# Attention of 16 heads: two groups of four heads share the rows of their products, the maxima are written in place, and the first routing is spread over sequences 5 to 14

### Which function is being tuned?

```python
x = x + L0_attn(layernorm(x))       # softmax over an axis of length 1
x = x + L0_ffn(layernorm(x))        # a gated scan of 32 steps
x = x + L1_attn(layernorm(x))       # below
x = x + L1_ffn(layernorm(x))        # 64 experts, best 8 of 4 of 8 groups, and a shared one

def L1_attn(x):                     # 16 heads of 8
    q, k = heads(x @ Wq) + pos, heads(x @ Wk) + pos
    v = heads(x @ Wv)
    scores = einsum('bhqd,bhkd->bhqk', q, k) * 128 ** -0.5
    scores = where(causal_mask, -max, scores)
    out = einsum('bhqk,bhkd->bhqd', softmax(scores, -1), v)
    return out.reshape(B, S, 128) @ Wo

def gate(x):                        # the routing, per chunk of 512 rows
    scores = sigmoid(x @ gate_w.T)
    # two best of each group of 8 -> 4 best groups -> 8 best experts -> normalised weights * 2.5
```

### What does the change do?

- The heads are dealt to the groups anew: groups 0 and 1 (and 2 and 3) now hold neighbouring heads, and the value columns of an odd group start 16 columns earlier, so its 8 values and its sum land in the upper 16 of the 32 output rows. The odd group's product is added onto the even group's, in the same 32 rows.
- The copy of the product, its two transposes, the reciprocal and the multiplication run once for two groups, behind the odd one; each reciprocal has 16 columns in place of 8 and each multiplication 128 in place of 64.
- The maxima are written straight into the operand of the transposing matmul (every 32nd column, two buffers in turn). The instruction that negated them is gone; the rows of the keys that were 1.0 are -1.0.
- The routing of the first chunk spans sequences 5 to 14 in place of 7 to 14; its TensorE steps stand in even groups alone, and the odd groups wait until their results have been used. Sequences 1 to 4 run in the loop.

```diff
--- before.py
+++ after.py
@@ -52,12 +52,12 @@
         "compare": 16, "ties": 16, "rank": 18, "reach": 19, "best": 20, "replace": 21, "replace_more": 22,
         "chosen": 23, "masked": 23, "sum": 25, "weights": 26, "turn_weights": 28}
 AHEAD = 5
-EXPLICIT = 7
-FIRST = {"stats": 0, "variance": 1, "rstd": 1, "norm0": 3, "norm1": 4, "turn0": 5, "high0": 5, "low0": 5, "logits0": 7,
-         "exp0": 7, "turn_exp0": 8, "plus0": 8, "turn1": 9, "high1": 9, "invert0": 9, "low1": 9, "logits1": 11,
-         "exp1": 11, "turn_exp1": 12, "plus1": 12, "invert1": 13, "biased": 14, "pairs": 15, "fours": 16, "groups": 17,
-         "compare": 18, "ties": 19, "rank": 20, "reach": 21, "best": 22, "replace": 23, "replace_more": 24,
-         "chosen": 25, "masked": 26, "sum": 27, "weights": 28, "turn_weights": 29}
+EXPLICIT = 5
+FIRST = {"stats": 0, "variance": 2, "rstd": 2, "norm0": 4, "norm1": 5, "turn0": 6, "high0": 6, "low0": 6, "logits0": 8,
+         "exp0": 8, "turn_exp0": 10, "plus0": 10, "invert0": 11, "turn1": 12, "high1": 12, "low1": 12, "logits1": 14,
+         "exp1": 14, "turn_exp1": 16, "plus1": 16, "invert1": 17, "biased": 18, "pairs": 19, "fours": 21, "groups": 22,
+         "compare": 24, "ties": 25, "rank": 26, "reach": 27, "best": 28, "replace": 30, "replace_more": 31,
+         "chosen": 32, "masked": 33, "sum": 35, "weights": 36, "turn_weights": 38}
 SLOTS = 4
 
 C_ID, C_POS, C_QLO, C_KLO, C_TRI, C_SUM, C_END = 0, 128, 640, 641, 642, 706, 722
@@ -129,12 +129,12 @@
         COLS = sb("COLS", [P, 3 * B])
         BUF = sb("BUF", [P, 3072])
         ROT = sb("ROT", [P, 1024])
-        VP = sb("VP", [P, 2 * 2 * HEADS * 32])
+        VPS = sb("VPS", [P, 16 + 2 * 2 * HEADS * 32])
+        VP = VPS[:, 16:]
         US = sb("US", [P, S])
-        RD = sb("RD", [P, 2 * 4])
+        RD = sb("RD", [P, 2 * 8])
         NOTE = sb("NOTE", [P, 1])
         GLANCE = sb("GLANCE", [P, 1])
-        MX = sb("MX", [P, 2 * 4])
         PRX = sb("PRX", [P, 1024], F32R)
         PRY = sb("PRY", [P, 1024], F32R)
         PRS = sb("PRS", [P, 512], F32R)
@@ -150,7 +150,6 @@
             W = sb_early("W", [P, 15 * 128])
             WQK = [[sb_early(f"W{m}S{part}", [P, P], F32R) for part in "hl"] for m in "qk"]
             HL0 = sb_early("HL0", [P, 1536], F32R)
-            M2T = sb_early("M2T", [P, S], F32R)
             OHS, OH2, OT = sb_early("OHS", [P, 4 * D]), sb_early("OH2", [P, 2 * D]), sb_early("OT", [P, S])
         WDL = sb("WDL", [P, UNITS * 128], F32R)
         WDH = sb("WDH", [P, UNITS * 128], F32R)
@@ -203,8 +202,8 @@
         t_norm, t_tr, t_hi, t_lo, v_mm, v_cp = (sem(n) for n in ("t_norm", "t_tr", "t_hi", "t_lo", "v_mm", "v_cp"))
         k_set, m_zero, v_set, pos_cp = (sem(n) for n in ("k_set", "m_zero", "v_set", "pos_cp"))
         km = [sem(f"km{g}") for g in range(GROUPS)]
-        qk_mm, qk_pos, qk_hi, qk_lo, s_mm, s_max, m_neg, m_tr, q_shift = (
-            sem(n) for n in ("qk_mm", "qk_pos", "qk_hi", "qk_lo", "s_mm", "s_max", "m_neg", "m_tr", "q_shift"))
+        qk_mm, qk_pos, qk_hi, qk_lo, s_mm, s_max, m_tr, q_shift = (
+            sem(n) for n in ("qk_mm", "qk_pos", "qk_hi", "qk_lo", "s_mm", "s_max", "m_tr", "q_shift"))
         st_mm, prob, masked, pv_mm, u_cp, u_tr, u_rec, o_norm = (
             sem(n) for n in ("st_mm", "prob", "masked", "pv_mm", "u_cp", "u_tr", "u_rec", "o_norm"))
         first_mask = sem("first_mask")
@@ -236,7 +235,7 @@
         QS = [KQ[g][:, 1024:1280] for g in range(GROUPS)]
         Q2 = [YHI[:, 3328 + p * 256:3584 + p * 256] for p in range(2)]
         MTP = PS[:, 1024:1280]
-        M2 = M2T[:, :]
+        M2 = [PRS[:, p * S:(p + 1) * S] for p in range(2)]
         QKF = [ROT[:, p * 512:(p + 1) * 512] for p in range(2)]
         PR = [BUF[:, p * 1536:(p + 1) * 1536] for p in range(2)]
         VPB = [VP[:, p * 1024:(p + 1) * 1024].rearrange("p (t h c) -> p t h c", t=2, c=32) for p in range(2)]
@@ -253,10 +252,17 @@
         CST = [COLS[:, n * B:(n + 1) * B] for n in range(3)]
         XV = X[:, :].rearrange("p (t d) -> p t d", d=D)
 
+        def head(gr, j):
+            return 8 * (gr // 2) + 2 * j + gr % 2
+
+        def value_columns(par, t, h):
+            at = par * 1024 + t * 512 + h * 32 + 16 * (1 - h % 2)
+            return VPS[:, at:at + 32]
+
         def spread_head(gr, j, par):
             return (KQ[gr][32 * j + 8:32 * j + 32, :].bitcast(F32)
                     .rearrange("p (n c) -> p n c", c=256)[:, j:5:4 - j, :],
-                    HL[par][32 * gr + 8 * j:32 * gr + 8 * j + 8, :].bitcast(F32))
+                    HL[par][HD * head(gr, j):HD * head(gr, j) + HD, :].bitcast(F32))
 
         def x_bank(b):
 
@@ -440,10 +446,10 @@
             pool.wait_ge(gu_split, 1)
             g.tensor_tensor(GUS[1], GUS[2], GUS[0], ALU.subtract).then_inc(gu_split, 1)
 
-            g.memset(M2.bitcast(F32), 0.0).then_inc(m_zero, 1)
+            g.memset(PRS[:, :].bitcast(F32), 0.0).then_inc(m_zero, 1)
 
             def clear_values():
-                g.memset(VP[:, :], 0.0).then_inc(v_set, 1)
+                g.memset(VPS[:, :], 0.0).then_inc(v_set, 1)
                 pool.wait_ge(v_set, 1)
                 for p in range(2):
                     g.memset(VPB[p][:, :, :, HD:HD + 1], 1.0).then_inc(v_set, 1)
@@ -453,7 +459,7 @@
                 g.memset(KQ[gr].bitcast(F32), 0.0).then_inc(k_set, 1)
                 pool.wait_ge(k_set, 5 * gr + 1)
                 for j in range(4):
-                    g.memset(KM[gr][32 * j:32 * j + 1, j * 256:(j + 1) * 256].bitcast(F32), 1.0).then_inc(k_set, 1)
+                    g.memset(KM[gr][32 * j:32 * j + 1, j * 256:(j + 1) * 256].bitcast(F32), -1.0).then_inc(k_set, 1)
                 pool.wait_ge(k_set, 5 * (gr + 1))
 
             def rstd_tiles(k, variances, cols):
@@ -659,9 +665,8 @@
                                  QKF[par][:, (1 - m) * 256:(2 - m) * 256].unsqueeze(1).broadcast_to([P, 2, 256]),
                                  ACT.Copy).then_inc(qk_hi, 1)
 
-            def u_copy(b, gr):
-                n = b * GROUPS + gr
-                act.wait_ge(pv_mm, n + 1)
+            def u_copy(b, half):
+                act.wait_ge(pv_mm, b * GROUPS + 2 * half + 2)
                 s.activation(US[:, :], PBU, ACT.Copy).then_inc(u_cp, 1)
 
             def o_copy(b):
@@ -696,10 +701,10 @@
                         act.wait_ge(pv_mm, GROUPS * b + gr - 1)
                         act.wait_ge(g_cwtr, 1)
                         s.activation(CWT0, PBH, ACT.Copy).then_inc(g_cwt, 1)
-                    if gr >= 2:
-                        u_copy(b, gr - 2)
-                    elif not first:
-                        u_copy(b - 1, gr + 2)
+                    if gr == 3:
+                        u_copy(b, 0)
+                    elif gr == 1 and not first:
+                        u_copy(b - 1, 1)
                     if gr == 0 and not last:
                         high_parts(b + 1, 1 - par)
                     if gr == 3 and before(b + 2):
@@ -812,9 +817,8 @@
                             routing(c + 1)
 
 
-            u_copy(15, 2)
             silu(0, 0)
-            u_copy(15, 3)
+            u_copy(15, 1)
             silu(0, 1)
             high_hidden(0, 0)
             silu(0, 2)
@@ -1020,10 +1024,10 @@
             def shift_rows(b, gr):
 
                 n = b * GROUPS + gr
-                pe.wait_ge(m_neg, n + 1)
+                pe.wait_ge(s_max, 3 * n + 3)
                 for t in range(2):
                     cols = slice(t * 128, (t + 1) * 128)
-                    ins = mm(MTP[:, cols], M2[:, cols], IDR[:, :], start=True, stop=True)
+                    ins = mm(MTP[:, cols], M2[gr % 2][:, cols], IDR[:, :], start=True, stop=True)
                 ins.then_inc(m_tr, 1)
 
             def scores_t(b, gr):
@@ -1043,31 +1047,28 @@
             def probs_values(b, gr, par):
 
                 n = b * GROUPS + gr
-                if not begins(b) or gr > 0:
-                    pe.wait_ge(o_norm, n)
+                if gr % 2 == 0 and (not begins(b) or gr > 0):
+                    pe.wait_ge(o_norm, 2 * b + gr // 2)
                 pe.wait_ge(masked, 2 * n + 2)
                 for j in range(4):
-                    h = GROUPS * gr + j
-                    dst = PB[32 * j:32 * j + 32, 0:256]
-                    mm(dst, VPB[par][:, 0, h, :], PR[gr % 2][:, j * 256:(j + 1) * 256], start=True, stop=True,
+                    mm(PB[32 * j:32 * j + 32, 0:256], value_columns(par, 0, head(gr, j)),
+                       PR[gr % 2][:, j * 256:(j + 1) * 256], start=gr % 2 == 0, stop=True,
                        tile_position=(0, 32 * j), skip_group_check=True)
                 for j in range(4):
-                    h = GROUPS * gr + j
-                    ins = mm(PB[32 * j:32 * j + 32, 128:256], VPB[par][:, 1, h, :],
+                    ins = mm(PB[32 * j:32 * j + 32, 128:256], value_columns(par, 1, head(gr, j)),
                              PR[gr % 2][:, 1024 + j * 128:1152 + j * 128], start=False, stop=True,
```

(86 more changed lines are left out.)

### What did one profiled run look like?

The page is one execution under the profiler, slowest core; times in us unless marked ns, Lnnn a source line. Parts: engine busy times, 40 slices in busy tenths (PEclk is TensorE's granted clock), DMA queues, the critical chain, the costliest instruction groups (busy, mean ns, idle before and its releaser), DMA issues.

```text
span 931.6 us, 19732 instructions
## 1 busy us (share of the span) xinstructions
PE 886.2 (95%) x5292; PEld 700.0 (75%) x5292; DVE 776.0 (83%) x1753; ACT 562.6 (60%) x941; POOL 570.3 (61%) x672
## 2 busy tenths in 40 slices
PE   3788799999999999999999999999999999999998
PEld 2666577777777776788888888888888888888886
DVE  5886889999899997798698698698698698797664
ACT  0344477776777777655756656656656656656554
POOL 6121685555555667667567567567567567567665
PEclk9999999999999999999999999999999999999999
DMA  9200233333333333334334334434434334435431
GB/s 347 88 0 1 35 51 54 53 48 53 51 46 50 52 52 84 102 119 138 125 119 137 125 117 138 125 118 137 125 119 136 126 118 137 124 118 138 137 128 56
DMA packets 65591, 93.75 MB, mean 101 GB/s; under 512 B 11088, under 2 KB 30672, under 8 KB 65264
## 3 DMA queue, kind: packets, MB, share of 16 engines
q1 hardware_dynamic: 65432, 92.89, 36.2%
q10 hardware_dynamic: 88, 0.10, 0.0%
HBM read 77.15 MB, written 3.15 MB: 86 GB/s over the span
## 4 chain that ended last, share of the span: by engine, by line
PE 83%; DVE 8%; POOL 3%; issue 2%; ACT 2%; DMA 1%; DVEq 0%; ACTq 0%; POOLq 0%
PE PS L852 7%; PE PS L853 7%; PE PS L851 7%; PE PT L851 6%; PE PT L853 6%; PE PT L852 6%; PE PB L1255 6%; PE PB L1256 6%; PE PB L1258 6%; PE PS L1014 4%; PE PB L1052 3%; PE PT L1037 3%; PE PT L1039 2%; DVE MX L1461 2%; PE PB L1066 1%
## 5 line engine op out<-in xcount | busy, mean ns | idle before, releaser
L1790 DVE TENSOR_TENSOR BUF<-PS,CWB 128x512 f32<-128x512 f32 x256 | 174.9, 683 | 74.8 <-ACT PS L784 63.9
L784 ACT ACTIVATE PS<-PS 128x512 f32<-128x512 f32 x256 | 149.1, 582 | 109.0 <-PE PS L853 106.6
L1798 DVE TENSOR_TENSOR BUF<-BUF,PT 128x512 f32<-128x512 f32 x192 | 131.9, 687 | 12.0 <-DVE BUF L1790 2.9
L1461 DVE TENSOR_REDUCE MX<-PS 128x2 f32<-128x512 f32 (+1 forms) x192 | 128.1, 683 | 9.7 <-PE PS L1016 5.9
L557 POOL TENSOR_TENSOR PRX<-BUF,PRX 128x512 fp32r<-128x512 f32 x64 | 82.9, 1296 | 56.7 <-ACT PRX L794 56.4
L557 POOL TENSOR_TENSOR WL<-BUF,WH 128x512 fp32r<-128x512 f32 x64 | 82.9, 1295 | 50.7 <-ACT WH L794 50.6
L557 POOL TENSOR_TENSOR PRY<-BUF,PRY 128x512 fp32r<-128x512 f32 x64 | 83.0, 1297 | 50.0 <-ACT PRY L794 50.0
L676 ACT ACTIVATE BUF<-PT 128x1536 f32<-128x1536 f32 x64 | 92.9, 1451 | 22.4 <-PE PT L1039 22.0
L852 PE MATMUL PS<-YLO,GUH 128*128 (+1 forms) x264 | 103.7, 393 | 0.0
L853 PE MATMUL PS<-YHI,GUL 128*128 (+1 forms) x264 | 103.6, 393 | 0.0
L851 PE MATMUL PS<-YHI,GUH 128*128 (+1 forms) x264 | 103.4, 392 | 0.0
(11 more groups left out here) (374 smaller groups left out, 2261.5 us busy)
## 6 DMA issues: line engine op xcount, KB each, us to landing
CWB<-CWD SPq DMA_DIRECT2D x512, 128.0 KB, 2.8
YLO<-YHI SPq DMA_DIRECT2D x96, 48.0 KB
YLO<-HL SPq DMA_DIRECT2D x94, 48.0 KB
GUW<-gu SPq DMA_DIRECT2D x1, 4224.0 KB, 16.1
WD<-wd SPq DMA_DIRECT2D x1, 2112.0 KB, 22.1
X<-x SPq DMA_DIRECT2D x4, 512.0 KB, 5.9
out<-X SPq DMA_DIRECT2D x8, 256.0 KB, 3.3
YHI<-HL SPq DMA_DIRECT2D x32, 48.0 KB
```

The source lines that it names most:

```text
L784: s.activation(EG[u % 3], EG[u % 3], ACT.Silu).then_inc(e_silu, 1)
L1461: v.tensor_reduce(MX[:, col:col + 512 // k], PS[:, bank * 512:(bank + 1) * 512].rearrange("p (j k) -> p j k", k=k), AX.X, ALU.max).then_in ...
L1790: v.tensor_tensor(SIL[u % 2], EG[u % 3], CW[u % SLOTS], ALU.mult).then_inc(e_act, 1)
L1798: v.tensor_tensor(PRF[u % 4], SIL[u % 2], EU[u % 3], ALU.mult).then_inc(e_prod, 1)
```

### How fast was the old version?

| | before |
|---|---|
| three runs | 933.08 to 935.36 us, median 933.99 us |
| profiled execution | 933.3 us, its span 931.6 us |
| granted TensorE clock, mean | 0.993 of full speed |
| PE (TensorE matmul) busy | 886.2 us, 95% |
| PEld (TensorE weight load) busy | 700.0 us, 75% |
| DVE (VectorE) busy | 776.0 us, 83% |
| ACT (ScalarE) busy | 562.6 us, 60% |
| POOL (GpSimd) busy | 570.3 us, 61% |
| chain that ended last | PE 83%, DVE 8%, POOL 3%, issue 2%, ACT 2% |

### What did the forecast say?

The prediction took TensorE to bound the attention stage, with VectorE nearly as full. It summed 7.7 us for transposes and 2.5 us for waits to 10.2 us off 934.0, thus 923.8 us, between 917 and 929.5.

### Faster or slower?

The kernel now needs 0.68% less time.

| | before | after |
|---|---|---|
| median | 934.51 us (5 runs, 933.08 to 935.36) | 929.48 us (5 runs, 926.47 to 929.80) |
| ratio, 95% interval | | 0.9932 [0.9916, 0.9949] |
| profiled execution, its span | 933.3, 931.6 us | 929.8, 927.9 us |
| granted TensorE clock, mean | 0.993 | 0.988 |

What follows compares the result with a forecast made beforehand.

Steps and rivals of the forecast that it cites:

- TensorE bounds the attention: Attention stage: from 160 to 192 us the waits run almost wholly through TensorE, one group every 3.5 to 4.2 us.
- The transposes give 7.7 us: Attention, every second group: two transposes of the product go, 32 pairs at 0.24 us each, 7.7 us saved.
- Half of the waits for the shifted queries vanish, 2.5 us net: Second score matmul's waits, 8.7 us: some 4 us vanish behind even groups, wider division behind odd ones returns about 1.5.
- The negation adds nothing to the sum: Attention: the negation of the maxima was not on the chain of waits; removing it adds slack and saves no time.
- The routing fits into other groups: Attention: routing moves to other groups with the same work and was expected to fit into VectorE's new slack.
- The road to no gain that the forecast named: Odd attention groups, with copy, transposes, wider division and routing waits, lose 0.3 us in each of 32; time stays 934 us.

### Why the forecast had the direction right and the size too large

**Main cause of the gain.** The attention stage became 9.9 us shorter, 233.2 to 223.3 us between its first and last addition to x (223.4 in the changed kernel without the padding, which the sums here use). Two things did it.

- The rows that two groups share, with 32 pairs of transposes gone, give the larger part: with the new routing schedule and the negation in both, the attention took 233.1 us without shared rows and 226.3 with them, 6.8 us less. In the loop, where no routing steps stand, they save 0.36 us a sequence (46.25 to 45.18 us for three), or 5.4 us if the 15 intervals measured all gain alike. The other 1.4 us are presumably the division that now runs half as often, beside routing steps; no run took it alone, nor the transposes or copies alone.
- The negation that is gone gives 2.9 us: with it put back into the changed kernel (and the padding out) the attention took 226.3 us, against 223.4 without it. This is relief of VectorE, and it is worth time almost only in sequences that also hold routing steps; in three sequences of the loop it is 0.1 us.

**Main cause of the shortfall.** The attention's gain is that of the forecast, 9.9 against 10.2 us, but the kernel gained 0.7%, about 6 us (5.0 by the medians). In the expert stage, which the change does not touch, 3.0 us are lost, 481.2 to 484.2 between the first and the last transposes of its sums, because 16 columns of padding ahead of the value tile move it and the tiles behind it by 64 bytes. The kernel before with this padding alone took 484.2 us in that stage, 0.4 us more in the stretch ahead of it, and 1.0041 of its time as a whole; the changed kernel without it took 481.2 us and 925.0 us as a whole, ratio 0.9902. The forecast had looked only at the stage that the change is about and had no term for the place of tiles. The 9.8 us of the attention less the 3.5 that the padding costs before and in the expert stage are 6.3 us, the measured 0.7%. With 923.8 us forecast and 929.48 measured, that the time still lies in the range, which ended at 929.5, is luck.

**"TensorE bounds the attention": true of the loop, a third of the stage.** In the loop of the kernel before TensorE is full and a sequence takes 15.42 us. Where routing steps stand it is not; the loop comes first, then eight sequences with such steps (columns: stretch, length, busy us (count) of PE, PEld, DVE, ACT, POOL, granted clock, DMA share, GB/s):

```profile
139.40:216.50 77.10, 77.00 (x764) 58.48 (x760) 70.69 (x166) 57.72 (x86) 44.20 (x85) 1.00 0.36 53
216.50:347.00 130.50, 127.29 (x1240) 96.36 (x1236) 121.88 (x319) 93.53 (x144) 76.74 (x146) 1.00 0.34 50
```

TensorE idles 0.1 us in the first stretch and 3.2 us in the second, and a sequence of the second takes 16.28 us. So of the 6.9 us that its eight sequences take above the loop's rate 3.2 are idle time of TensorE; the rest is its own part of the routing or lies hidden in the modelled durations. The forecast read one stretch of the loop (160 to 192 us) and took it for the whole.

**"The transposes give 7.7 us": too much.** The forecast priced a pair at its share of the chain of waits, 0.24 us. The loop gives 0.36 us a sequence for two pairs, 0.18 each even if all of it is put down to them, so 32 pairs are at most 5.8 us. The starts on TensorE's timeline come nearer, 0.16 us a pair or 5.1 us: in the kernel before a pair starts at 176.40 and the next matmul at 176.56, in the kernel after at 168.36 and 168.52.

```profile
176.40 0.41 PE L1066 MATMUL PB<-CF,US 128*128 128x128 f32 x2
176.56 0.47 PE L997 MATMUL PS<-YLO 128*128 128x512 f32 x1
...
168.36 0.41 PE L1067 MATMUL PB<-CF,US 128*128 128x128 f32 x2
168.52 0.49 PE L1001 MATMUL PS<-YHI 128*128 128x512 f32 x1
```

**"Half of the waits for the shifted queries vanish, 2.5 us net": wrong in the loop.** Behind an even group the division is gone, but VectorE still cannot take the first maximum before its scores are there (it waits 3.4 us for them in three sequences of the changed kernel's loop), and the shift stands behind it. The waits of the loading engine for the shift were 2.9 us in five sequences of the loop and are 1.6 us in three, about 0.55 us a sequence both times. Behind the loop, with the same schedule and the negation in both, they fell from 6.5 to 5.4 us with the shared rows. (The forecast's 32 x 0.05 us is 1.6 and not 1.5; it changes nothing here.) That the division would be wider by 0.1 us held: the reciprocal and the multiplication took 203 + 224 ns and take 254 + 291. The Trainium skill, Vector Engine (DVE) Microarchitecture Reference, section 5.2, gives about 75 ns an instruction and 1.04 ns a column; by that, 64 columns more cost an estimated 67 ns, and the multiplication shows it (224 to 291 ns). The 8 columns more of the reciprocal would cost an estimated 8 ns by it; it grew by 51, and the measurement decides.

**"The negation adds nothing to the sum": the step that failed.** The forecast held that the negation was not on the chain of waits and so adds only slack. It holds in the loop, where writing the maxima in place, with the negation gone and nothing else changed, saved nothing (46.25 to 46.23 us for three sequences). Over the whole attention the same edit alone saved 3.5 us, all of it behind the loop, where routing steps share VectorE, and the kernel took 0.9961 of its time. This omission (2.9 us in the changed kernel) and the terms that were too high (7.7 + 2.5 us where the shared rows gave 6.8) offset each other. So the sum for the stage, 10.2 us, came near the measured 9.9 by luck.

**"The routing fits into other groups": right.** With the new schedule alone in the kernel before the attention took 233.1 us and the kernel 1.0012 [1.0000, 1.0025]; the eight sequences that had routing steps already gain 1.9 us, and the two that newly have them lose 1.8.

**The clock at the start of the attention.** The profiled execution of the changed kernel reached its first addition 4.2 us later than the one before, because TensorE's granted clock stayed at half from its restart at 107.6 us until about 124 us, and before only until about 110. Nothing here ties this to the change. The changed kernel without padding had full clock again at about 112 us, and the kernel before with only the maxima in place reached its first addition as late as 142.8 us (before 139.4, changed 143.6), at half clock in most of the stretch to 124 us; over runs of the kernel before the mean clock went from 0.987 to 0.994 and the span from 936.2 to 931.2 us, over five of the changed one from 0.988 to 0.996 and from 927.9 to 924.6. The Trainium skill, TensorE: Matmul & The Clock Gate, section "What's actually happening", says that the same kernel has a different number of slow matmuls from run to run; the mean clocks here, which differ between runs of one kernel, agree with that.

**The road to no gain that the forecast named**, odd groups holding TensorE up by what even ones gain, did not come about: sequences in the loop are shorter by 0.36 to 0.42 us.

### What carries over to other kernels?

Cut both traces at instructions that they share and compare stage by stage: here a sum that came out near for one stage hid a loss of 3 us in another that only a move of tiles had caused. After adding or resizing a tile, look at the rate of stages that were not touched, and measure the old kernel with the new layout. And read each kind of stretch on its own: an instruction off the path in the plain loop was on it where other work shared its engine.

### What did the runs show of the hardware?

- The place of tiles in SBUF changes TensorE's rate. With equal work at full clock a stage of 481.2 us took 484.2 us with the value tile and all tiles behind it 64 bytes further on, and 486.5 us with only the last three moved; the groups of matmuls that grew most went from 389 to 396 and from 391 to 398 ns, one of them on operands that had not moved, and one group fell from 396 to 391. In the profiled executions the stage took 481.2 us in all five kernels with the old places of these tiles and 484.2 in both with the padding, so it is no scatter; the 486.5 us stand on one run. The Trainium skill, SBUF — State Buffer, section "SBUF: two separate sides", has TensorE wait for no other engine at its ports; no run here shows whether these 3 us are a wait at a port or something else.
- After the same kind of idle time of 3.4 to 4.0 us the granted clock stayed at half for anything from about 3 to 16 us (to about 110 us before, 112 in the changed kernel without padding, 124 in the changed one), in kernels whose work there was alike.
